# Projections of a graph layer: their drain moved behind the next tile's work on VectorE and ScalarE

## The edit

Three moves, nothing added or removed. On VectorE, z and the low parts go from behind `guess` to behind `rounds` and `smallest_kept`. On ScalarE, the first evaluation (`relu_sum`, `sign_sum`) goes ahead of the copies of the projections. On SyncE, the load of the first turned half goes directly behind the second store, ahead of the pieces.

```diff
@@ sync: body @@
                     store_turned(G - 1, 1)
+                    load_turned(G - 1, 0)
                     pieces(first_piece[n, b] + RING)
-                    load_turned(G - 1, 0)
                     load_turned(G - 1, 1)
@@ scalar: body @@
                 if tile(b + 1):
                     powers(n, b + 1, MID)
+                if tile(b + 2):
+                    relu_sum(n, b + 2, FIRST)
+                    sign_sum(n, b + 2, FIRST)
                 if n == 0 and has_event(b - 1):
...
                     if r is not None and r < NT:
                         nc.scalar.copy(XB[:, r, :], ps_y0).then_inc(y0_ready, 1)
-                if tile(b + 2):
-                    relu_sum(n, b + 2, FIRST)
-                    sign_sum(n, b + 2, FIRST)
@@ vector: body @@
                 if tile(b + 2):
                     guess(n, b + 2)
+                if tile(b):
+                    if G > 0:
+                        v.wait_ge(m_stored[1], 64 * G)
+                    list_below(G, 1)
+                    fence()
+                    above(G)
+                    segments(SEGS // 2, SEGS)
...
+                if tile(b):
+                    fence()
+                    rounds()
+                    smallest_kept(p)
                 if n == 0 and tile(b - 2):
 
                     v.wait_ge(v_ready, b - 1)
...
                 if tile(b):
-                    if G > 0:
-                        v.wait_ge(m_stored[1], 64 * G)
-                    list_below(G, 1)
-                    fence()
-                    above(G)
-                    segments(SEGS // 2, SEGS)
...
-                if tile(b):
-                    fence()
-                    rounds()
-                    smallest_kept(p)
                     V.scalar_tensor_tensor(ekeep, bad, 0.0, estar, ALU.is_equal, ALU.mult)
```

More of the change, by code:

```diff
@@ L1170, in body @@
                     guess(n, b + 2)
[L1171 to L1181, removed]
                 if tile(b):
@@ L1197, in body @@
                     smallest_kept(p)
+                if n == 0 and tile(b - 2):
+                    v.wait_ge(v_ready, b - 1)
+                    v.wait_ge(y0_ready, min(b + 1, NT))
+                    if b - 2 > 0:
+                        v.wait_ge(z_stored, 16 * (b - 2))
+                    V.tensor_tensor(z_t[:], ps_z, XA[:, b - 2, 0:D], ALU.add).then_inc(z_ready, 1)
+                    v.wait_ge(hi_ready, b - 1)
+                    V.tensor_tensor(kq_t[A:P, 0, :], ps_kq[A:P, 0:P], kq_t[A:P, 0, :].bitcast(F32), ALU.subtract)
+                    V.tensor_tensor(kq_t[:, 2, :], ps_kq[:, P:2 * P], kq_t[:, 1, :].bitcast(F32),
+                                    ALU.subtract).then_inc(kq_ready, 1)
+                if tile(b):
                     V.scalar_tensor_tensor(ekeep, bad, 0.0, estar, ALU.is_equal, ALU.mult)
```

## The computation

```python
Xf = Xa = X = h
Z = 0
R = adj + eye(N); R = R / R.sum(-1, keepdims=True)
for n in range(2):
    q, k = Xa @ W1.T @ W2.T, Xa @ W3.T
    probs = softmax(q @ k.T)
    A = probs, kept in falling order until the mass before an entry reaches 0.9, rows rescaled to 1
    Xf = R @ Xf
    Xa = A @ Xa
    Z = Z + Xf @ U1[n].T + Xa @ U2[n].T
out = x + layernorm(X + Z) * ln_g + ln_b
```

## Where the time went without the edit

| | before |
|---|---|
| median of three runs | 2742.54 us |
| the profiled execution's own time | 2747.07 us |
| its span | 2745.3 us |
| TensorE matmul busy | 2358.7 us (86%) |
| VectorE busy | 2144.4 us (78%) |
| ScalarE busy | 1849.2 us (67%) |
| GpSimd busy | 1133.7 us (41%) |
| mean granted TensorE clock | 0.932 |

### One profiled run, no edit

How to read it: one execution, slowest core, us unless ns; L and a number is a source line. 1 busy time by engine, 2 the same in 40 slices (tenths; PEclk the granted TensorE clock), 3 DMA queues, 4 the chain that set the end, 5 groups by cost and what they waited for, 6 DMA issues and landing times.

```text
span 2745.3 us, 37561 instructions
## 1 busy us (share of the span) xinstructions
PE 2358.7 (86%) x10308; PEld 1996.2 (73%) x10308; DVE 2144.4 (78%) x5462; ACT 1849.2 (67%) x1331; POOL 1133.7 (41%) x2952
## 2 busy tenths in 40 slices
PE   6679999999999999999879699889869999999644
PEld 3567878777887777787767588778757887778534
DVE  6287777787777788777762789989989988999884
ACT  3677677677677677776605877767747777777640
POOL 0143333433333334343301455545635655555452
PEclk9889999999999999999999899999989999999877
DMA  4257657657657766756766477757657776777544
GB/s 157 69 128 179 157 154 195 170 154 181 161 154 190 182 163 161 180 158 166 196 163 206 116 200 200 197 136 193 175 144 192 190 194 188 193 200 196 122 104 112
DMA packets 692720, 458.06 MB, mean 167 GB/s; under 512 B 554656, under 2 KB 609504, under 8 KB 676000
## 3 DMA queue, kind: packets, MB, share of 16 engines
q1 hardware_dynamic: 692384, 454.64, 62.9%
HBM read 297.24 MB, written 157.29 MB: 166 GB/s over the span
## 4 chain that ended last, share of the span: by engine, by line
issue 40%; DVE 16%; POOLq 14%; PE 12%; SPq 6%; POOL 5%; DVEq 4%; DMA 3%
POOLq L451 14%; PE psA L618 9%; SPq L353 4%; DVEq L803 3%; DMA AT<-t_s 3%; DVE M L896 3%; DVE cand L903 3%; DVE E L1104 2%; DVE E L980 2%; DVE M L1097 2%; POOL thr L485 2%; PE psR L599 1%; SPq L364 1%; POOL frac L461 1%; DVE order L913 1%
## 5 line engine op out<-in xcount | busy, mean ns | idle before, releaser
L618 PE MATMUL psA<-XA,AT 128*128 128x256 f32 x4096 | 987.9, 402 | 225.1 <-DMA AT<-t_s 225.1
L618 PEld LDWEIGHTS psA<-XA,AT 128*128 128x128 f32 x4096 | 849.7, 209 | 355.0 <-DMA AT<-t_s 246.2
L719 ACT ACTIVATE sink<-E,thr 128x4096 uint8<-128x4096 f32 x192 | 712.2, 3709 | 188.0 <-POOL thr L485 113.7
L726 ACT ACTIVATE sink<-E,thr 128x4096 uint8<-128x4096 f32 x192 | 712.3, 3710 | 15.0 <-issue 0.4
L599 PE MATMUL psR<-XA,adj 128*128 128x257 f32 x2048 | 462.6, 382 | 11.6 <-DMA adj<-adj_dram 11.6
L599 PE MATMUL psR<-XB,adj 128*128 128x256 f32 x2048 | 457.5, 382 | 3.1 <-DMA adj<-adj_dram 3.1
L599 PEld LDWEIGHTS psR<-XA,adj 128*128 128x128 f32 x2048 | 389.3, 191 | 75.8 <-DMA adj<-adj_dram 16.9
L599 PEld LDWEIGHTS psR<-XB,adj 128*128 128x128 f32 x2048 | 392.9, 192 | 59.2 <-DMA adj<-adj_dram 3.5
L1104 DVE TENSOR_SCALAR_CACHE_REDUCE E<-psL 128x1024 f32<-128x1024 f32 x256 | 308.9, 1220 | 144.9 <-PE psL L579 133.7
L903 DVE MAX8 cand<-M 128x8 f32<-128x256 f32 x1040 | 352.2, 413 | 6.2 <-issue 1.5
L768 ACT ACTIVATE E<-E,negmax 128x4096 f32<-128x4096 f32 x64 | 237.2, 3706 | 161.6 <-DVE negmax L1148 161.6
(11 more groups left out here) (159 smaller groups left out, 2350.7 us busy)
## 6 DMA issues: line engine op xcount, KB each, us to landing
adj<-adj_dram SPq DMA_DIRECT2D x512, 256.0 KB, 8.5
t_s<-M SPq DMA_DIRECT2D x512, 256.0 KB, 4.1
AT<-t_s SPq DMA_DIRECT2D x512, 256.0 KB, 6.7
qt<-q_s SPq DMA_DIRECT2D x64, 128.0 KB, 9.7
XB<-x_dram SPq DMA_DIRECT2D x4, 1024.0 KB, 9.6
z_s<-z_t SPq DMA_DIRECT2D x32, 128.0 KB, 8.7
q_s<-kq_t SPq DMA_DIRECT2D x32, 128.0 KB, 8.2
v_s<-v_t SPq DMA_DIRECT2D x32, 128.0 KB, 8.0
```

What stands on the lines that cost most here:

```text
L618: last = nc.tensor.matmul(psA[:, 0:D], lhs[:, h, j // 2, j % 2], XA[:, jt, 0:D], start=(jt == 0), stop=(jt == NT - 1))
L719: nc.scalar.activation(sink[:], E[G % 3][:], ACT.Relu, bias=thr[p], scale=-1.0, accum_out=rsum[p])
L726: nc.scalar.activation(sink[:], E[G % 3][:], ACT.Sign, bias=thr[p], scale=-1.0, accum_out=ssum[p]).then_inc(sums_ready[role], 1)
```

## Timing with the edit

Change in run time: -4.2%.

The changed kernel takes 2626.85 us, the median of four runs (2623.86 to 2635.46), against 2745.17 us for the kernel before in the runs beside it: a ratio of 0.9575, 95% interval 0.9539 to 0.961.

What follows compares the result with a forecast made beforehand. TensorE was to bind step 0 at 36.6 us a tile, taken as 38 against 40.4; 2.4 us over 32 tiles, about 77 us, off 2,742.5 gave 2,665 us, range 2,630 to 2,715.

Steps and rivals of the forecast that it cites:

- Where the change acts: Step 0 alone: projections exist only there, and in step 1 no adjacency pieces stand between second store and first load.
- VectorE's wait of 3.9 us a tile for the copies goes: Step 0, VectorE: 97.3 us of waits for ScalarE's projection copies, 25 times in the 1,000 us read, disappear.
- ScalarE's wait of 4.5 us a tile for the projection goes as well: Step 0, ScalarE: going from the exponential into the first evaluation removes its wait for TensorE's projection, 4.5 us a tile.
- The load's place: SyncE's queue: turned tile leaves about 4 us earlier, load ahead of two pieces; should cover most attention waits, 3.6 us each.
- TensorE binds then: Step 0: with the chain cut, TensorE without gaps and at full clock sets the tile's time, 36.6 us.
- floor: Step 0, TensorE's gapless time a tile at full clock: 40.4 x 309/341, that is 36.6 us.
- the allowance: Step 0: 38 us a tile taken instead of 36.6, for gaps and lowered clock from tiles on the dropped-ties path.
- The base of 40.4 us: Step 0's tile time before the change, from 28 writes of z lying 1,090.1 us, 27 periods, apart.
- VectorE's own time: Step 0: a tile without VectorE's waits for copies and logits, 40.4 - 3.9 - 2.5 = 33.9 us, below TensorE's 36.6.
- The way to be slower: Late z delays SyncE's stores and next transposes; TensorE gains 1 us wait a tile, 2,775 us; slower given 0.04.

## Looking back

### Why the prediction was wrong in its size and right in its direction

The main cause of the measured gain: in step 0 the turned tile came back from memory too late for attention, because VectorE stood still for ScalarE's copies in the middle of making it and because its load was queued behind two adjacency pieces. TensorE was idle for 53.8 of 888 us, 46.5 of them in front of attention, and ran at 0.96 of its clock; after the change it is idle for 0.8 us at 1.00, and a tile takes 35.85 us instead of 39.79. Against 2744 to 2750 us before, the kernel took 2675.45 us with VectorE's move alone, 2691.33 with the load's alone, and 2629.74 with both and ScalarE's left out, which is the whole change's 2626.85 within the interval. The two single gains, 2.81% and 2.30%, add up to 5.1%; 4.25% came, because TensorE then has no gap left to give.

- **Where the change acts: right.** It was said to act in step 0 alone. From the first z to the last 122.0 us went, and in step 1 2.1.
- **VectorE's wait of 3.9 us a tile for the copies goes: right.** No wait of z for a copy is left. Its worth was less than its length: 2.84 us a tile with this move alone.
- **ScalarE's wait of 4.5 us a tile for the projection goes as well: true and worth nothing.** It moved to other places: from 322 to 1,210 us ScalarE waits 86.5 us for transposes, 45.2 us for attention and 33.1 us for a threshold, 165 us in all; with its move left out of the change it waits 162 us, and a tile takes as long. Alone the move made the kernel slower, 2825.14 us, as VectorE then waited 8.6 us a tile for the copies.
- **The load's place: right in kind, not priced.** It had been told in half a sentence, as part of what covers attention's waits. Alone it took the tile from 39.79 to 37.93 us, and left out of the change it costs 1.2 us a tile (37.07 us). The load starts about 1.7 us earlier relative to the store (0.1 us behind it instead of 1.8 in the mean); alone, this move shrank the gaps from 3.6 to 1.6 us each, and the clock fell less (0.99 against 0.96). The Trainium skill, page "TensorE: Matmul & The Clock Gate", section "HAM oscillation — how this bites in real kernels", describes TensorE falling back to the lower clock when it waits for a DMA, with the matmuls behind the wait running cold. This case's trace agrees for ten of the eleven gaps of 3.58 us and more in the kernel before: attention's 32 records took up to 10.10 us behind them, and 7.20 us behind the eleventh, of 3.66 us.
- **TensorE binds then: right, and its floor a little too high.** From the rates of a usual window and a full one, 309 and 341 records in 74 us, it was put at 36.6 us a tile. The window taken for full still had 0.9 us of idle time (73.08 us busy of 74); really full ones hold 347, and the tile takes 35.85.
- **The step that failed is the allowance on top of it.** A tile was forecast at 38 us instead of 36.6, to allow for gaps from tiles with dropped ties (equal probabilities at the cut, which take VectorE through a longer path) and for the clock that these gaps would lower. No tile of step 0 drops ties: the first of the three operations at the head of that path starts at 1831.0 us in the kernel before and at 1710.7 us in the changed one, both in step 1. From 322 to 1,210 us there is one gap of 0.8 us left in the changed kernel and the clock is 1.00. 38 less 35.85 is 2.15 us a tile, or 67 us over 31 periods: 1.4 the allowance, 0.75 the floor. The base of 40.4 us, from a shorter stretch than the 39.79 of all 31 periods, took 0.6 us a tile of it back. Without the allowance the sum would have given 40.4 - 36.6 = 3.8 us over 32 tiles, 122 us, and 122.0 went in step 0; that this would have met it so closely is luck in part, as base and floor were too high by about the same.
- **VectorE's own time, put at 33.9 us a tile: near, but not the next wall.** In the changed kernel it waits 63.7 us for logits in the 888 us, 2.6 a tile, which leaves 33.3. With a quarter of step 0's adjacency product left out, 3.6 us a tile of TensorE's work, the tile fell to 35.43 us only, and attention waited for the turned tile again.
- **The way to be slower, a late z that holds up stores and TensorE's next transposes, didn't happen.** z is ready later in the body, but its store landed sooner once issued (a median of 1.7 us against 8.7). TensorE's transposes do have to wait for z and the low parts of the tile before by the program, but from 322 to 1,210 us TensorE has no idle time in front of them.

### What to carry to other kernels

An engine's wait in the middle of a chain is worth what the next engine's gap behind it shrinks by, and never more than the gaps in all; so price a change by the gaps of the engine that is to become full, with the lowered clock behind them, and look at every step that delays what ends them, down to the order of one queue. Check in the trace that the exceptions you allow for occur in the stretch at all. And before work is taken off the engine that is full now, see how far below the next wall lies: here only 0.4 us of 35.9 was to be had for 3.6 us of work left out.

### What was not expected of the hardware

- Gaps of the same kind cost very differently. In the kernel before 0.98 us cost just itself, and 3.58 us cost 2.9 us more in the 32 records behind it, at a granted clock of 0.50. Most short gaps did the one and most long gaps the other, but not all: 3.66 us once cost just itself, and with VectorE's move alone, where 14 of 15 gaps cost just themselves, the longest, 1.97 us, cost 1.7 us more (8.88 us against 7.20). So a gap made shorter can give back more than its own length, and the length alone doesn't say which. What else decides was not tried.
- The same 128 KB stores of z, of the queries and of v landed in a median of 1.7, 1.8 and 1.8 us instead of 8.7, 8.2 and 8.0 once they were issued later in the body. In neither kernel is an engine seen waiting for one of them from 322 to 1,210 us, and why they are quicker was not tried.
